# Quantizing the next token tile ahead of the rounding in a ternary FFN, and moving the key, value and receptance matmuls behind the scans in an RWKV attention

**Trace summary.** The page is one execution under the profiler, slowest core; times in us unless marked ns, Lnnn a source line. Parts: engine busy times, 40 slices in busy tenths (PEclk is TensorE's granted clock), DMA queues, the critical chain, the costliest instruction groups (busy, mean ns, idle before and its releaser), DMA issues.

```text
span 9217.3 us, 49373 instructions; the slowest of 8 cores (9106.8 to 9217.3 us)
## 1 busy us (share of the span) xinstructions
PE 3639.8 (39%) x15884; PEld 1597.8 (17%) x15884; DVE 2723.1 (30%) x2918; ACT 1079.2 (12%) x1625; POOL 654.3 (7%) x524
## 2 busy tenths in 40 slices
PE   0002553425353554333453545232553635431554
PEld 0000221212121221211121212221221212220221
DVE  3341113561211112563211111564112121365111
ACT  0001110112010110111010110111110101011110
POOL 0000110001010110001010100000110101000110
PEclk9999887658787788667887788666887778765888
DMA  8885335002334233202324233301323233300333
GB/s 214 265 258 132 95 92 119 9 0 82 85 98 120 89 101 97 40 0 70 86 88 131 80 103 93 62 0 46 100 91 110 82 103 98 83 0 28 96 104 102
DMA packets 1005001, 842.21 MB, mean 91 GB/s; under 512 B 637392, under 2 KB 899536, under 8 KB 989648
## 3 DMA queue, kind: packets, MB, share of 16 engines
q1 hardware_dynamic: 969744, 671.27, 27.1%
q10 hardware_dynamic: 30528, 142.62, 4.0%
q0 software_dynamic: 4480, 25.17, 1.3%
HBM read 536.89 MB, written 167.77 MB: 76 GB/s over the span
## 4 chain that ended last, share of the span: by engine, by line
PE 34%; DVE 25%; DMA 21%; ACT 8%; SPq 6%; issue 4%; another core or an unknown queue 1%; DVEq 0%; POOL 0%; ACTq 0%; POOLq 0%
PE psA L462 11%; PE psA L469 10%; DMA dslab<-scr_dT 8%; PE psA L543 7%; SPq L60 5%; PE psA L674 5%; DVE s2v L493 3%; ACT gate_w L478 3%; DMA scr_hq<-hqb 3%; ACT u_w L480 3%; PE psA L788 2%; DVE hqb L519 2%; DMA uslab<-scr_uT 2%; DVE lrp L664 1%; DVE lnm L324 1%
## 5 line engine op out<-in xcount | busy, mean ns | idle before, releaser
L462 PE MATMUL psA<-gslab,xqT 128*128 128x512 bf16 x4096 | 1036.7, 399 | 1841.9 <-DMA uslab<-scr_uT 1221.7
L543 PE MATMUL psA<-dslab,hqT 128*128 128x512 bf16 x4096 | 1074.8, 415 | 1510.3 <-DMA dslab<-scr_dT 1509.3
L485 POOL TENSOR_TENSOR hbuf<-gate_w,u_w 128x512 f16<-128x512 f32 x512 | 648.2, 1266 | 7878.7 <-ACT u_w L480 7878.7
L493 DVE TENSOR_REDUCE s2v<-hbuf 128x4 f32<-128x16384 f16 x16 | 275.5, 17220 | 3010.3 <-POOL hbuf L485 3010.3
L469 PE MATMUL psA<-uslab,xqT 128*128 128x512 bf16 x4096 | 1009.3, 391 | 0.0
L462 PEld LDWEIGHTS psA<-gslab,xqT 128*128 128x128 bf16 x4096 | 385.6, 100 | 2465.6 <-issue 2155.8
L543 PEld LDWEIGHTS psA<-dslab,hqT 128*128 128x128 bf16 x4096 | 399.6, 104 | 2185.6 <-issue 1876.8
L555 DVE SCALAR_TENSOR_TENSOR xres<-psA,dsc,xres 128x1024 f32<-128x1024 f32 x64 | 77.8, 1278 | 1860.3 <-PE psA L543 1860.3
L788 PE MATMUL psA<-woT,rwk 128*128 128x512 bf16 x512 | 167.3, 486 | 1023.4 <-DVE stQ L777 977.8
L478 ACT ACTIVATE gate_w<-psA,gsc 128x512 f32<-128x512 f32 x512 | 351.9, 687 | 1822.4 <-PE psA L469 1822.2
L469 PEld LDWEIGHTS psA<-uslab,xqT 128*128 128x128 bf16 x4096 | 411.8, 101 | 520.8 <-issue 125.7
(11 more groups left out here) (193 smaller groups left out, 2711.0 us busy)
## 6 DMA issues: line engine op xcount, KB each, us to landing
gslab<-scr_gT SPq DMA_DIRECT2D x128, 1024.0 KB, 5.3
uslab<-scr_uT SPq DMA_DIRECT2D x128, 1024.0 KB, 7.9
dslab<-scr_dT SPq DMA_DIRECT2D x512, 256.0 KB, 2.9
scr_hq<-hqb ACTq DMA_DIRECT2D x64, 1024.0 KB, 3.9
wbat<-Wg SPq DMA_DIRECT2D x8, 4096.0 KB, 23.8
wbat<-Wu SPq DMA_DIRECT2D x8, 4096.0 KB, 21.5
wbat<-Wd SPq DMA_DIRECT2D x8, 4096.0 KB, 21.8
xres<-x SPq DMA_DIRECT2D x4, 4096.0 KB, 14.1
```

The costliest lines, as they stand in the source:

```text
L462: inst = nc.tensor.matmul(psum(bk_g, IW), ap2(xqT, ct * TTILE + sub * P, P), ap2(gslab[sb_], ct * IW, IW), start=(ct == 0), stop=(ct == NC ...
L485: G.inc(nc.gpsimd.tensor_mul(ap2(hbuf, sub * II + iw * IW, IW), gate_w[sb_][:], u_w[sb_][:]))
L493: V.inc(nc.vector.tensor_reduce(s2v[:, 0:NSUB], ap3(hbuf, 0, NSUB, II, II), AXX, ALU.max, apply_absolute_value=True))
L543: inst = nc.tensor.matmul(psum(sub * NCW + cw, CW), ap2(hqT[hb], sub * P, P), ap2(dslab[hb], cw * CW, CW), start=(ic == 0), stop=(ic == NI ...
```

**Timings so far.**

- time, median of 3 (lowest, highest): 9177.64 us (9147.9, 9227.65)
- profiled execution, its time: 9218.96 us
- its span, slowest core: 9217.3 us
- PE busy: 3639.8 us, 39%
- DVE busy: 2723.1 us, 30%
- ACT busy: 1079.2 us, 12%
- POOL busy: 654.3 us, 7%
- chain that ended last: PE 34%, DVE 25%, DMA 21%, ACT 8%

**Computes.**

```python
def _act_quant(x):
    scale = 127.0 / jnp.clip(jnp.max(jnp.abs(x), axis=-1, keepdims=True), 1e-05)
    return jnp.clip(jnp.round(x * scale), -128.0, 127.0) / scale
def _bitlinear(x, w):                  # w is rounded to -1, 0, 1 times mean |w|
    return jnp.einsum('bsi,oi->bso', _act_quant(x), _weight_quant(w))
def ffn(x):                            # 1024 -> 4096 -> 1024
    return _bitlinear(silu(_bitlinear(x, w_gate)) * _bitlinear(x, w_up), w_down)
def attn(x):
    x_prev = shift of x by one token
    k  = (x_prev + mix_k * (x - x_prev)) @ Wk
    v  = (x_prev + mix_v * (x - x_prev)) @ Wv
    sr = sigmoid((x_prev + mix_r * (x - x_prev)) @ Wr)
    return (sr * wkv(w, u, k, v)) @ Wo # wkv: a recurrence over the tokens
x = x + 0.5 * ffn(layernorm(x))
x = x + attn(layernorm(x))
x = x + 0.5 * ffn(layernorm(x))
```

**Change tried.** The FFN's loop body is split into `quant`, `gu`, `rounds` and `down`, and `quant(t + 1)` is put between `gu(t)` and `rounds(t)`. The transposed input and its scales get two buffers; the rounding's f32 scratch is now `xnt_` rather than a tensor of its own. In attention the three mixed inputs of the next chunk are made in one go (`kvr_lerp`, into three buffers) ahead of the scans, and its matmuls and evictions (`kvr_mms`) stand behind the scans and ahead of the output matmuls.

```diff
-            xqT = fb("xqT", [P, NCT, TTILE], BF16)
+            xqT = [fb(f"xqT{i}", [P, NCT, TTILE], BF16) for i in range(2)]
-            h05f = fb("h05f", [P, II])
+            gsc2 = [fb(f"gsc2{i}", [P, NSUB]) for i in range(2)]
+            usc2 = [fb(f"usc2{i}", [P, NSUB]) for i in range(2)]
-            for tt in range(NTT):
+            def quant(tt):
...
-                G.wait(V)
-                TE.wait(V)
+            def gu(tt):
+                alt = tt % 2
+                for t_ in st["xqT_toks"][tt]:
+                    qtr.wait(TE, t_)
+                G.wait(V, st["rounds_v"].get(tt - 1, 0))
...
+            def rounds(tt):
...
-                    V.inc(nc.vector.tensor_scalar(h05f[:], ap2(hbuf, sub * II, II),
+                    V.inc(nc.vector.tensor_scalar(ap2(h05b, 0, II),
+                                                  ap2(hbuf, sub * II, II),
                                                   s2v[:, sub:sub + 1], RMAGIC,
                                                   ALU.mult, ALU.add))
...
+            def down(tt):
...
                 V.wait(V)
+                st["dn_evac"] = V.c
+                for bk in range(4):
+                    st["bank_evac"][bk] = (V, V.c)
+
+            quant(0)
+            for t in range(NTT):
+                gu(t)
+                if t + 1 < NTT:
+                    quant(t + 1)
+                rounds(t)
+                down(t)
             fctx.close()
...
-            def kvr(ch):
+            def kvr_lerp(ch):
...
+                V.wait(TE, kvr_te.get(ch - 1, 0))
+                for mi, mix in enumerate((mixk, mixv, mixr)):
                     mix_b = bass.AP(mix, 0, [[NCT, P], [1, NCT], [0, ACH]])
+                    xk_mi = ap3(xkb3, mi * NCT * ACH, NCT, ACH, ACH)
                     V.inc(nc.vector.tensor_tensor(lrp[:], cur, prv, ALU.subtract))
                     V.wait(V)
                     V.inc(nc.vector.tensor_tensor(lrp[:], lrp[:], mix_b, ALU.mult))
                     V.wait(V)
-                    V.inc(nc.vector.tensor_tensor(xkb[:], lrp[:], prv, ALU.add))
-                    TE.wait(V)
+                    V.inc(nc.vector.tensor_tensor(xk_mi, lrp[:], prv, ALU.add))
+                    V.wait(V)
+                lerp_v[ch] = V.c
+
+            def kvr_mms(ch):
+                slot = ch % 2
+                TE.wait(V, lerp_v[ch])
+                S.wait(V, wkv_vdone.get(ch - 1, 0))
+                for mi, (wt, dst) in enumerate((
+                        (wkT, k_sl[slot]), (wvT, v_sl[slot]),
+                        (wrT, sr_sl[slot]))):
...
-            kvr(0)
+            kvr_lerp(0)
+            kvr_mms(0)
             for ch in range(NACH):
                 if ch + 1 < NACH:
-                    kvr(ch + 1)
+                    kvr_lerp(ch + 1)
...
                 wkv_vdone[ch] = V.c
-                TE.wait(V)
-                wo_start = True
+                if ch + 1 < NACH:
+                    kvr_mms(ch + 1)
+                TE.wait(V, wkv_vdone[ch])
                 for tsub in range(ACH // P):
```

More of the change, by code:

```diff
@@ L310, in build_nc @@
         sA = sbt("sA", [P, NSUB])
+        dsc = sbt("dsc", [P, NSUB])
         invA = sbt("invA", [P, NSUB])
@@ L313, in build_nc @@
         usc = sbt("usc", [P, NSUB])
-        dsc = sbt("dsc", [P, NSUB])
         s2v = sbt("s2v", [P, NSUB])
@@ L362, in ln_tile @@
             V.wait(V)
-        state = {"xqT_te": 0, "hq_gu": {}, "xq_war": [None, None], "hq_war": [None, None]}
+        state = {"xqT_te": {}, "xq_war": [None, None], "hq_war": [None, None]}
         def ffn(q):
@@ L384, in ffn @@
             hqT = [fb(f"hqT{i}", [P, TTILE], BF16) for i in range(2)]
-            for tt in range(NTT):
+            gsc2 = [fb(f"gsc2{i}", [P, NSUB]) for i in range(2)]
+            usc2 = [fb(f"usc2{i}", [P, NSUB]) for i in range(2)]
+            st = {"xqT_toks": {}, "hq_toks": {}, "rounds_v": {}, "gu_te": {},
+                  "dn_evac": 0, "bank_evac": {}, "buf_free": {}}
+            def quant(tt):
                 alt = tt % 2
                 sxq = scr_xq[alt]
-                shq = scr_hq[alt]
                 if state["xq_war"][alt] is not None:
                     qtr.wait(nc.scalar, state["xq_war"][alt])
-                if state["hq_war"][alt] is not None:
-                    qtr.wait(nc.scalar, state["hq_war"][alt])
                 if state.get("xqb_tok") is not None:
@@ L408, in ffn @@
                                               127.0, None, ALU.mult))
-                V.inc(nc.vector.tensor_tensor(gsc[:, 0:NSUB], invA[:, 0:NSUB],
+                V.inc(nc.vector.tensor_tensor(gsc2[alt][:], invA[:, 0:NSUB],
                                               bass.AP(wsc, 0, [[6, P], [0, NSUB]]),
                                               ALU.mult))
-                V.inc(nc.vector.tensor_tensor(usc[:, 0:NSUB], invA[:, 0:NSUB],
+                V.inc(nc.vector.tensor_tensor(usc2[alt][:], invA[:, 0:NSUB],
                                               bass.AP(wsc, 2, [[6, P], [0, NSUB]]),
@@ L421, in ffn @@
                 nc.scalar.wait_ge(V.sem, V.c)
-                state["xqb_tok"] = qso.put(
+                tok = qso.put(
                     bass.AP(sxq.tensor, 0, [[C, P], [P * C, NSUB], [1, C]]),
                     xqb3[:])
[L425 to L429, removed]
-                for ct in range(NCT):
[L431 to L435, removed]
+                state["xqb_tok"] = tok
+                if state["xqT_te"].get(alt):
+                    nc.sync.wait_ge(TE.sem, state["xqT_te"][alt])
+                qso.wait(nc.sync, tok)
+                toks = []
+                for ct in range(NCT):
+                    toks.append(qtr.put(ap2(xqT[alt], ct * TTILE, TTILE),
+                                        sxq[:, ct * P:(ct + 1) * P],
+                                        transpose=True))
+                state["xq_war"][alt] = toks[-1]
+                st["xqT_toks"][tt] = toks
+            def gu(tt):
+                alt = tt % 2
+                for t_ in st["xqT_toks"][tt]:
                     qtr.wait(TE, t_)
+                G.wait(V, st["rounds_v"].get(tt - 1, 0))
+                bank_evac = st["bank_evac"]
+                buf_free = st["buf_free"]
                 tern_war = {}
-                bank_evac = {}
-                buf_free = {}
-                G.wait(V)
-                TE.wait(V)
                 for iw in range(NIW):
@@ L456, in ffn @@
                         bk_u = 2 * sb_ + 1
[L457 to L460, removed]
+                        for bk in (bk_g, bk_u):
+                            if bk in bank_evac:
+                                e_, c_ = bank_evac[bk]
+                                TE.wait(e_, c_)
                         for ct in range(NCT):
                             inst = nc.tensor.matmul(psum(bk_g, IW),
-                                                    ap2(xqT, ct * TTILE + sub * P, P),
+                                                    ap2(xqT[alt], ct * TTILE + sub * P, P),
                                                     ap2(gslab[sb_], ct * IW, IW),
@@ L478, in ffn @@
                         S.inc(nc.scalar.activation(gate_w[sb_][:], psum(bk_g, IW),
-                                                   ACT.Silu, scale=gsc[:, sub:sub + 1]))
+                                                   ACT.Silu,
+                                                   scale=gsc2[alt][:, sub:sub + 1]))
                         S.inc(nc.scalar.activation(u_w[sb_][:], psum(bk_u, IW),
-                                                   ACT.Copy, scale=usc[:, sub:sub + 1]))
-                        bank_evac[bk_g] = S.c - 1
-                        bank_evac[bk_u] = S.c
+                                                   ACT.Copy,
+                                                   scale=usc2[alt][:, sub:sub + 1]))
+                        bank_evac[bk_g] = (S, S.c - 1)
+                        bank_evac[bk_u] = (S, S.c)
                         G.wait(S)
-                        G.inc(nc.gpsimd.tensor_mul(ap2(hbuf, sub * II + iw * IW, IW),
-                                                   gate_w[sb_][:], u_w[sb_][:]))
+                        G.inc(nc.gpsimd.tensor_mul(
+                            ap2(hbuf, sub * II + iw * IW, IW),
+                            gate_w[sb_][:], u_w[sb_][:]))
                         buf_free[sb_] = G.c
                     tern_war[iw] = TE.c
-                state["xqT_te"] = TE.c
+                state["xqT_te"][alt] = TE.c
+                st["gu_te"][tt] = TE.c
+            def rounds(tt):
+                alt = tt % 2
+                shq = scr_hq[alt]
+                if state["hq_war"][alt] is not None:
+                    qtr.wait(nc.scalar, state["hq_war"][alt])
                 V.wait(G)
@@ L518, in ffn @@
                         qso.wait(V, hq_toks[-1])
-                    V.inc(nc.vector.tensor_scalar(hqb[:], h05f[:], RMAGIC, None,
```

(43 more changed lines are left out.)

**Outcome.** New time over old: 0.9728, so faster.

The changed kernel takes 8926.84 us (median of 10 runs, 8919.2 to 8946.26); the kernel before took 9176.06 us in 10 runs beside it. The ratio is 0.9728, with a 95% interval from 0.9711 to 0.9745: 249 us, or 2.7%, faster. The prediction was 8886 us, with a range from 8815 to 8965, and the time lies in it.

A forecast was written before the change was run, and what follows sets the result against it. It took the kernel to be bound by hand-overs where the change acts, not by an engine. From 9177.6 us it took 232 us for the FFN and 60 us for attention: 8886 us, range 8815 to 8965, held 8 times in 10.

The forecast's parts named there:

- The price: FFN, before the first rounding: VectorE's hoisted quantization, 30.4 us, still delays the down projection; 29 us come back per call.
- The step that failed: FFN, between one half tile's down projection and the next gate matmuls: of 63 us idle, 58 us go.
- The eviction itself: FFN gap ahead of the next gate matmuls: only the eviction, 4.9 us, stays in it.
- Attention: Attention's 12 chunks: about 6 us less in each, 72 us at most, counted as 60 us.
- a balance of terms: Attention, per chunk: 7.0 us of receptance matmuls added against savings of 1.7, 3.6, about 3 and 5.3 us.
- The output matmuls: Attention: they find a busy TensorE, so three waits of 3.9 us may become 2.1 us, saving 5.3 us.
- The wait for the exponentials: Attention: sigmoids no longer stand before the exponentials, saving about 3 of 5.96 us.
- The receptance matmuls: Attention: before beside the scans, they come onto the path, 8 groups at 0.87 us, 7.0 us.
- The key and value evictions: Attention: two groups finished ahead save 1.7 us; two pauses of 2.23 us shrink to 0.45, saving 3.6 us.
- the waits of the output additions: Attention, at the output matmuls: three waits of 3.9 us may become 2.1 us, 5.3 us in all.
- The strongest case against: FFN transfers crowd the rounding's stores, 58 us stay, 29 us a call and 7 us a chunk are added: 9494 us.

**Why the prediction was right, and where its terms were off.**

**The main cause.** In each of the 8 FFN calls the quantization of the second tile of tokens, its store to DRAM, eight transposing DMAs and the first slab loads stood one behind another in a gap in which TensorE was idle. The change starts them ahead of the rounding of the first tile, and the gap, the eviction included, fell from 59.4 to 5.4 us (means of 64 calls, from the start of the eviction to the first gate matmul). With the order of the calls put back alone, the kernel took 9155.43 us against 9195.85 before, and the gap was 59.8 us again; with only the FFN part of the change it took 9024.24 us. The gain is thus made of 54.0 us a call, 432 us, less what was paid for it. A faster TensorE is no part of these 54 us: from the first gate matmul of the second tile to its rounding the kernel took 159.7 us before and 159.4 after (means of 64 calls).

**The price was foreseen.** The prediction held that VectorE's part of the quantization would still delay the down projection, by 29 us a call, as it now runs ahead of the rounding on the same engine. From GpSimd's last product to the rounding of tile 1 it measured 27.7 us, where it had been 0.2 (means of 64 calls); in the stretch from the start to the first rounding it was 27.9 us, the figure used below. A kernel with this part beside the down projection, and the eight transposes issued within its loop, took 8795.39 us, a ratio of 0.9572 against the change's 0.9728. There the rounding began 27.5 us earlier again and the first down projection took 4.2 us longer, so the delay came from the place of the quantization on VectorE.

**The step that failed is a size.** The prediction let 58 us go from each gap; 54.0 us went, and over 8 calls that is 32 us of the 41 us by which the forecast of 8886 us was too low. It read the gap from the first FFN of the slowest core, 62.9 us from the eviction's start. Among the 64 gaps of that execution the mean is 59.4, and 62.9 is the largest: the row that was multiplied by 8 was the worst of its kind. Attention's 6 us, and 6 us that the prediction had no term for, go the same way; the price, 9 us smaller than forecast, goes the other. That makes 35 of the 41 us; the rest is about what lies between the 257 us of the traces, a mean over the cores, and the 249 us of the slowest core's time. The eviction itself did keep its 4.9 us in the gap as predicted.

**Attention was small and came nearly as forecast.** Predicted 60 us, measured 54 us in the timelines, and 40 us in the kernel that had the new attention without the FFN's new order (interval 32 to 60). The step behind it was a balance of terms, called about 6 us a chunk (the terms as written add up to 6.6), of which 5 were counted. In the second chunk of the first quarter the period from mixing to mixing went from 120.1 to 115.8 us, 4.3 us. The timeline of the kernel after, in that chunk, behind the scans:

```profile
1784.62 1.22 DVE L766 TENSOR_TENSOR scw<-b2w,v_sb 128x1024 f32<-128x1024 f32 x1 [3.48 <-ACT b2w L764]
...
1855.08 0.42 DVE L719 CAST v_sb<-psA 128x256 f16<-128x256 f32 x1 [0.45 <-PE psA L711]
1855.92 1.28 ACT L724 ACT_TABLE_LOAD   x1 [20.53 <-PE psA L711]
1857.22 0.66 ACT L724 ACTIVATE sr_sb<-psA 128x256 f16<-128x256 f32 x2
1857.71 5.15 PEld L711 LDWEIGHTS psA<-xkb,wrT 128*128 128x128 bf16 x48 [1.28 <-issue]
1857.75 5.40 PE L711 MATMUL psA<-xkb,wrT 128*128 128x256 bf16 x48 [1.03 <-ACT sr_sb L724]
...
1864.98 0.69 DVE L835 TENSOR_TENSOR xres<-xres,psA 128x512 f32<-128x512 f32 x1 [9.48 <-PE psA L828]
...
1867.81 0.69 DVE L835 TENSOR_TENSOR xres<-xres,psA 128x512 f32<-128x512 f32 x1 [2.14 <-PE psA L828]
```

The output matmuls behave as predicted: the later additions wait 2.14 us, where they waited up to 3.8 us when TensorE came idle from the scans. The granted clock says why. One output group of the same chunk before and one after (columns: window, length, then busy us of PE, PEld, DVE, ACT and POOL, the granted clock, DMA share, GB/s):

```profile
1897.13:1900.70 3.57, 3.57 (x8) 0.99 (x8) 0.00 (x0) 0.00 (x0) 0.00 (x0) 0.50 0.00 0
1865.81:1867.70 1.89, 1.89 (x8) 0.68 (x8) 0.00 (x0) 0.00 (x0) 0.00 (x0) 1.00 0.00 0
```

Both are the second group of four. Before, TensorE had been idle for 59 us ahead of the first group, and the eight matmuls of the second still took 3.57 us at a clock of 0.50 (1.2 GHz); after, behind the receptance matmuls, they took 1.89 us at 1.00 (2.4 GHz).

Four terms were too kind. The wait for the exponentials fell to 3.48 us, not to 3, as the load of their table (1.28 us) stays ahead of the 2.20 us that the other waits of this kind take. The receptance matmuls came onto the path with 1.03 us beyond their 7.0, since the sigmoid's own table load, once beside the scans, now holds two banks. The key and value evictions, from the mixed input or the scans' end to the last of them, gave 4.6 us in this chunk where 5.3 were forecast, as the key's first pause shrank only from 2.37 to 1.79 us. And the waits of the output additions were read from the chunk where they are longest: over the first three chunks of all quarters and cores the second and third addition waited 3.5 and 2.8 us before and 2.2 after, 1.9 us less together where 3.5 of the forecast were theirs.

The Trainium skill, in "ScalarE: Activation LUTs", section "What ACT_TABLE_LOAD costs", puts a load at about 1283 ns, the same for every table set; the trace's 1.28 us agrees.

**Not foreseen, and small.** The first down projection with its rounding took 2.9 us longer a call, 23 us in all, and the turn from one quarter to the next was 5.7 us shorter beyond the 27.9 us, 17 us in all. With the other terms (-432, +223, -54) they close the account of the traces at -257 us. The cause of these two wasn't isolated: the first was 1.2 to 2.9 us longer than before in all variants that left the down projection's loop alone, the second 3.2 to 5.7 us shorter in all variants, both also with the old order of calls, and each figure stands on one profiled execution.

**The strongest case against did not come about.** It had the transfers crowd the rounding's stores and the gap stay, for 9494 us. The eight transposes were issued from 1048.4 to 1058.7 us beside a 17.2 us maximum that moves no data by DMA, so no transfer of the rounding was there to collide with. The stretch behind it was longer by 2.9 us, and that is the most that could be laid on them. One link of the old gap can be checked: the store of the quantized tile, 1 MB, took 4.4 us from its issue (1208.45) to the first transpose (1212.88); over all 128 such stores of the kernel before the median is 4.4 us, the range 4.3 to 6.2. The Trainium skill, in "DMA: Bandwidth & Descriptors", section "Anatomy of one DMA — SWDGE (gpsimd) path", fits GpSimd-issued DMAs with about 2.0 us plus the bytes over 436 GB/s; an estimate by that is 4.4 us, and the trace agrees for this store, which ScalarE issued. The 64 stores of the rounded activations, also of 1 MB and from ScalarE, landed after 3.9 us in the median, half a microsecond sooner than that estimate.

**What to carry to other kernels.**

When a chain of compute, store, transpose and load stands between two stages, start it earlier, but ask which of its engines is also the engine of the stage that it now precedes: here 54 us of gap were saved for 28 us of new delay, and placing the VectorE part one stage later, where that engine only waits, gave 18 us a call back by the time and 23 by the two stretches it touches. When one row is multiplied by the number of calls, look at the spread of its kind first; the worst instance cost this forecast 32 us, and the output additions repeat it on a smaller scale. And follow each idle wait in its own row: the gain stood ahead of the gate matmuls, the price ahead of the down projection.

**What the runs showed of the hardware that was not expected.**

The down projection's loop runs at either level of TensorE's clock, by turns within one call. Three bursts of it that follow one another, in the first FFN of the kernel with the FFN part alone, and a window over each, of which the second leaves out the start of its burst (columns of the last three rows: window, length, then busy us of PE, PEld, DVE, ACT and POOL, the granted clock, DMA share, GB/s):

```profile
1189.71 3.68 PE L565 MATMUL psA<-dslab,hqT 128*128 128x512 bf16 x16 [2.81 <-DMA dslab<-scr_dT]
1196.19 4.90 PE L565 MATMUL psA<-dslab,hqT 128*128 128x512 bf16 x16 [2.80 <-DMA dslab<-scr_dT]
1204.97 5.30 PE L565 MATMUL psA<-dslab,hqT 128*128 128x512 bf16 x16 [3.88 <-DMA dslab<-scr_dT]
...
1189.70:1193.50 3.80, 3.68 (x16) 1.40 (x16) 0.00 (x0) 0.00 (x0) 0.00 (x0) 1.00 0.28 89
1197.70:1201.10 3.40, 3.39 (x13) 1.24 (x11) 0.00 (x0) 0.00 (x0) 0.00 (x0) 0.83 0.03 7
1205.00:1210.30 5.30, 5.27 (x16) 1.83 (x16) 0.00 (x0) 0.00 (x0) 0.00 (x0) 0.68 0.20 53
```

The same 16 matmuls of 512 columns took 3.68 us at a granted clock of 1.00, which is 2.4 GHz, and 5.30 us when it was 0.68 on average, most of the burst at 1.2 GHz. TensorE had waited for weight rows before each: 2.81 us before the first, almost the same before the second, within which the clock fell, and 3.88 us before the last. The stretch from rounding to eviction of tile 1 lies between 152 and 169 us among the 64 calls of the changed kernel. How much of that spread is the clock wasn't isolated, but it bounds what a single profile can say of a few us a call.
